# Half of the last stage's gate and up weights turned in the drain of the second cross attention

## The edit

The high and low weight tensors of the MLP are now the same memory as the cross attention's high and low fused query weights, allocated outside both. Four of the eight jobs of gate and up weights are turned in the cross attention's steps 64 to 66, into banks 0 to 3, once the last projection has read the fused weights and the last exponentials their banks. The low halves of these four are made by VectorE ahead of the last update of x. The last weight slice is scaled after step 63's softmax and after the last low half but one, and the last rounding of h goes ahead of it on VectorE and GpSimd. In the MLP two jobs are turned ahead of the first transpose of h and two behind it; all four are copied in the loop's step 1, and the first half of the first batch waits for none of them.

```diff
+def gate_up_job(k):
...
+    return k % (2 * EC) // EC, k % EC, k // (2 * EC)
...
+def job_source(weights, k, i):
...
+    w, c, half = gate_up_job(k)
+    at = w * EC * INTER + (4 * half + i) * EMBED + c * P
+    return weights[:, at:at + P]
...
+def job_target(split, k):
+    w, c, half = gate_up_job(k)
+    at = w * EC * INTER + c * INTER + half * 512
+    return split[:, at:at + 512]
...
-        wqk_split = [sbuf(f"{half}_wqk", [P, EC, HEADS * P], F32R) for half in ("high", "low")]
+        wqk_split = [part[:, :].rearrange("p (c n) -> p c n", c=EC) for part in split]
         wo_split = [sbuf(f"{half}_wo", [P, HEADS, EMBED], F32R) for half in ("high", "low")]
...
+                    if g == 0 and t == PAIRS:
+                        for part in range(3):
+                            round_h(t - 2, part)
                     if g == 0 and pair_there(t - 1):
                         round_slice(BOTH * (t - 1) + 1, 1)
...
-                    if g in (1, 2, 3) and pair_ahead(t - 2):
+                    if g in (1, 2, 3) and pair_ahead(t - 2) and t < PAIRS:
                         round_h(t - 2, g - 1)
...
+            def copy_late_weights(jobs):
+                act.wait_ge(q_filled, GROUPS * PAIRS)
+                for k in jobs:
+                    act.wait_ge(turned_filled, k + 1)
+                    act.activation(job_target(split[0], k), core.banks[k][:, :], ACT.Copy).then_inc(turned_high, 1)
...
+                    if i == GROUPS * PAIRS:
+                        copy_late_weights((0, 1))
+                    if i == GROUPS * PAIRS + 1:
+                        copy_late_weights((2, 3))
...
+            def make_low_late_weights():
+                for k in range(TURNED_EARLY):
+                    dve.wait_ge(turned_high, k + 1)
+                    dve.tensor_tensor(job_target(split[1], k), core.banks[k][:, :], job_target(split[0], k).bitcast(F32),
+                                      ALU.subtract).then_inc(turned_low, 1)
...
                         row_maxima(i, g % 2)
+                    if g == 0 and t == PAIRS:
+                        exponents_h(t - 2)
+                        rounder_h(t - 2)
                     if there(i - 2):
                         make_low_heads(i - 2, g % 2)
+                    if g == 0 and t == PAIRS:
+                        scale_slice(BOTH * (t - 1) + 1, 1)
                     if g == 5 and pair_ahead(t - 1):
                         shift_h(t - 1)
...
-                    if g == 0 and pair_ahead(t - 2):
+                    if g == 0 and pair_ahead(t - 2) and t < PAIRS:
                         exponents_h(t - 2)
-                    if g == 1 and pair_ahead(t - 2):
+                    if g == 1 and pair_ahead(t - 2) and t < PAIRS:
                         rounder_h(t - 2)
...
                         k = (g - 2) // 3
                         make_low_hT(BOTH * (t + 1) + k, 1 - s, k)
+                    if i == GROUPS * PAIRS + 2:
+                        make_low_late_weights()
                     if g in (2, 3) and pair_there(t - 1):
                         k = g - 2
                         update_x(BOTH * (t - 1) + k, t - 1, 1 - s, k)
-                    if g in (4, 7) and pair_there(t):
+                    if g in (4, 7) and pair_there(t) and (g, t) != (7, PAIRS - 1):
                         scale_slice(BOTH * t + g // 6, g // 6)
...
+            def turn_late_weights(jobs):
+                pe.wait_ge(slice_rounded, -(-2 * EC * INTER // SLICE))
+                pe.wait_ge(low_ready, BATCHES)
+                pe.wait_ge(probs_ready, GROUPS * PAIRS)
+                for k in jobs:
+                    for m in range(4):
+                        last = pe.transpose(core.banks[k][:, m * P:(m + 1) * P], job_source(to_quantise, k, m),
+                                            core.ident[:, :])
+                    last.then_inc(turned_filled, 1)
...
+                    if i == GROUPS * PAIRS:
+                        turn_late_weights((0, 1))
                     if there(i - 2):
                         add_output(i - 2, g2 % 2, p2, s2, g2)
                     if there(i - 1):
                         weigh_context(i - 1, g0 % 2, p0, s0, g0)
+                    if i == GROUPS * PAIRS:
+                        turn_late_weights((2, 3))
             pairs_in_turn(step)
...
-        weight_banks = [core.banks[k] for k in (5, 6, 1, 2, 3, 4, 7)]
+        weight_banks = [core.banks[k] for k in (5, 6, 7, 3)]
...
             fetch_h(0)
-            turned_to_sbuf(range(0, GATE_UP_JOBS))
 
             def step(t, s):
+                if isinstance(t, int) and t == 1:
+                    turned_to_sbuf(range(TURNED_EARLY, GATE_UP_JOBS))
                 for j in range(HALVES):
...
             left.dve(dve, LEFT_BY_PAIR)
-            for k in range(GATE_UP_JOBS):
-                dve.wait_ge(weights_ready, k + 1)
-                dve.tensor_tensor(split_at(1, k), weight_banks[k % 7][:, :], split_at(0, k).bitcast(F32), ALU.subtract)\
-                   .then_inc(weights_low, 1)
+            def make_low_weights():
+                for k in range(TURNED_EARLY, GATE_UP_JOBS):
+                    dve.wait_ge(weights_ready, k - TURNED_EARLY + 1)
+                    dve.tensor_tensor(job_target(split[1], k), weight_banks[k - TURNED_EARLY][:, :],
+                                      job_target(split[0], k).bitcast(F32), ALU.subtract).then_inc(weights_low, 1)
 
             def step(t, s):
-                if isinstance(t, int) and t == 0:
+                if isinstance(t, int) and t == 1:
+                    make_low_weights()
...
-            turn_weights(range(0, GATE_UP_JOBS))
...
+            turn_weights((4, 5))
...
             def step(t, s):
                 for j in range(HALVES):
-                    if isinstance(t, int) and t == 1:
-                        pe.wait_ge(weights_low, 2 * EC * (j + 1))
+                    if isinstance(t, int) and t == 1 and j == 1:
+                        pe.wait_ge(weights_low, GATE_UP_JOBS - TURNED_EARLY)
                     if batch_there(t - 1):
                         project(t - 1, j)
                     if batch_there(t - 2):
                         turn_inner(t - 2, s, j)
                 if isinstance(t, int) and t == 1:
-                    turn_weights(range(GATE_UP_JOBS, WEIGHT_JOBS))
+                    turn_down(range(GATE_UP_JOBS, WEIGHT_JOBS))
                 if batch_there(t):
                     turn_h(t)
+                if isinstance(t, int) and t == 0:
+                    turn_weights((6, 7))
                 if batch_there(t - 2):
                     if isinstance(t, int) and t == 2:
-                        pe.wait_ge(weights_ready, WEIGHT_JOBS)
+                        pe.wait_ge(weights_ready, WEIGHT_JOBS - TURNED_EARLY)
                     down(t - 2)
             batches(pe, step)
...
+            with nc.sbuf_tensor("quantised_h", [P, BATCHES * EMBED], F32) as quantised_h, \
+                    nc.sbuf_tensor("late_high", [P, 2 * EC * INTER], F32R) as late_high, \
+                    nc.sbuf_tensor("late_low", [P, 2 * EC * INTER], F32R) as late_low:
+                split = [late_high, late_low]
```

More of the change, by code:

```diff
@@ L1250, in pairs_in_turn, with masked_cross_attention @@
         step(t, t % 2)
-def masked_cross_attention(nc, core, dram, next_weights, quantised_h):
+INTER = 1024
+GATE_UP_JOBS, TURNED_EARLY = 2 * EC * INTER // 512, 4
+def gate_up_job(k):
[8 more added lines that the diff above has]
+    return split[:, at:at + 512]
+def masked_cross_attention(nc, core, dram, next_weights, quantised_h, split):
     HEADS, D = 16, P
@@ L1323, in masked_cross_attention @@
         keys_loaded = [sem(f"keys_loaded{s}") for s in range(2)]
+        turned_filled, turned_high, turned_low = sem("turned_filled"), sem("turned_high"), sem("turned_low")
         fused_filled, fused_high, fused_low = sem("fused_filled"), sem("fused_high"), sem("fused_low")
@@ L2558, in _, with mx_mlp @@
             batches(pe, step)
-def mx_mlp(nc, core, dram, out, quantised_h):
+def mx_mlp(nc, core, dram, out, quantised_h, split):
     n = 5
-    INTER = 1024
     TILES = INTER // P
     HALVES = INTER // 512
-    GATE_UP_JOBS, WEIGHT_JOBS = 2 * EC * INTER // 512, 3 * EC * INTER // 512
+    WEIGHT_JOBS = 3 * EC * INTER // 512
     SCALE_STEPS = 5
@@ L2574, in mx_mlp @@
         w_down = core.region[1 - n % 2][:, 0:EC * INTER].rearrange("p (i n) -> p i n", i=TILES)
-        split = [sbuf(f"{name}_weights", [P, 2 * EC * INTER], F32R) for name in ("high", "low")]
         w_gate, w_up = ([w[:, k * EC * INTER:(k + 1) * EC * INTER].rearrange("p (c n) -> p c n", c=EC) for w in split]
@@ L2604, in mx_mlp @@
         block = ctx.enter_context(nc.Block())
[L2606 to L2613, removed]
         def late(t):
@@ L2681, in turned_to_sbuf @@
                 for k in jobs:
-                    act.wait_ge(weights_filled, k + 1)
+                    act.wait_ge(weights_filled, k - TURNED_EARLY + 1)
```

(27 more changed lines are left out.)

## What the kernel has to compute

```python
def _L1_xattn_ref(text_hidden, vision_tokens, vision_mask, Wq, Wk, Wv, Wo):
    q, k, v = ...           # 16 query heads, 8 key and value heads, 128 wide
    scores = jnp.einsum('bhtd,bhsd->bhts', q, k) / scale
    scores = jnp.where(mask, scores, -jnp.inf)
    attn = jnp.nan_to_num(jax.nn.softmax(scores, axis=-1), nan=0.0)
    out = jnp.einsum('bhts,bhsd->bhtd', attn, v)
    return out.transpose(0, 2, 1, 3).reshape(B, T_text, N_HEADS * HEAD_DIM) @ Wo

def _mx_dequant(t):         # blocks of 32 along the last dimension
    scales = jnp.maximum(max_abs / 448.0, 1e-30)
    q = (blocks / scales[..., None]).astype(jnp.float8_e4m3fn).astype(jnp.float32)
    return (q * scales[..., None]).reshape(rows, feat)

def _L1_ffn_ref(x, gate_w, up_w, down_w):      # 256 -> 1024 -> 256
    gate = _mx_dequant(x2d) @ _mx_dequant(gate_w).T
    up = _mx_dequant(x2d) @ _mx_dequant(up_w).T
    h = jax.nn.silu(gate) * up
    return _mx_dequant(h) @ _mx_dequant(down_w).T

x = x + _L1_xattn_ref(_layernorm(x), ctx_1024, mask, ...)
x = x + _L1_ffn_ref(_layernorm(x), gate_w, up_w, down_w)
```

## Where the time went without the edit

| | |
|---|---|
| median of three runs | 1606.15 us |
| profiled execution, its own time | 1601.65 us |
| its span | 1599.8 us |
| TensorE busy | 1493.5 us (93%) |
| VectorE busy | 1034.3 us (65%) |
| ScalarE busy | 962.4 us (60%) |
| GpSimd busy | 724.0 us (45%) |
| granted TensorE clock, mean | 0.984 of full speed |
| last stage begins (first instruction) | 1407.35 us |

### One profiled run, no edit

How to read it: one execution, slowest core, us unless ns; L and a number is a source line. 1 busy time by engine, 2 the same in 40 slices (tenths; PEclk the granted TensorE clock), 3 DMA queues, 4 the chain that set the end, 5 groups by cost and what they waited for, 6 DMA issues and landing times. The chain is left out here.

```text
span 1599.8 us, 30144 instructions
## 1 busy us (share of the span) xinstructions
PE 1493.5 (93%) x10240; PEld 1216.6 (76%) x10240; DVE 1034.3 (65%) x2403; ACT 962.4 (60%) x2591; POOL 724.0 (45%) x876
## 2 busy tenths in 40 slices
PE   5999889999999999899997889899999999979998
PEld 2666568888888888688874555489999999867886
DVE  4676667777777777454446777655565666668876
ACT  2766567777777777332226777577777777632221
POOL 3666535555555555222333333113344443447775
PEclk9999999999999999899999999999999999999999
DMA  6000020000000000000012000020000000000000
GB/s 240 2 2 2 1 93 5 3 5 3 5 3 4 3 3 3 22 1 1 1 37 96 1 2 1 21 82 8 8 8 8 8 5 1 1 1 14 14 14 14
DMA packets 15609, 29.82 MB, mean 19 GB/s; under 512 B 1505, under 2 KB 12002, under 8 KB 14690
## 3 DMA queue, kind: packets, MB, share of 16 engines
q1 hardware_dynamic: 15458, 27.89, 4.8%
HBM read 25.79 MB, written 2.10 MB: 17 GB/s over the span
## 5 line engine op out<-in xcount | busy, mean ns | idle before, releaser
L1387 POOL TENSOR_TENSOR weights_even<-weights_even,cross_reciprocal 128x512 f32<-128x512 f32 x64 | 66.6, 1041 | 202.4 <-DVE cross_reciprocal L1606 202.4
L921 POOL TENSOR_TENSOR weights_odd_early<-weights_odd_early,cross_reciprocal 128x512 f32<-128x512 f32 x64 | 66.7, 1042 | 197.7 <-DVE cross_reciprocal L1059 197.7
L1466 ACT ACTIVATE weights_even<-bank,cross_shift 128x128 f32<-128x128 f32 x256 | 90.7, 367 | 79.8 <-DVE cross_shift L1598 79.8
L1122 PEld LDWEIGHTS bank<-ident,weights_odd_early 128*128 128x128 f32 x768 | 94.0, 141 | 45.4 <-issue 32.9
L1122 PE MATMUL bank<-ident,weights_odd_early 128*128 128x128 f32 x768 | 115.9, 274 | 3.0 <-DVE weights_odd_early L1042 2.4
L962 ACT ACTIVATE weights_odd_early<-bank,cross_shift,cross_q_rms 128x128 f32<-128x128 f32 x256 | 113.5, 455 | 2.2 <-DVE cross_shift L1036 2.2
L1848 POOL TENSOR_TENSOR mlp_low_inner<-mlp_inner,mlp_high_inner 128x512 fp32r<-128x512 f32 x36 | 48.8, 1354 | 130.4 <-ACT mlp_high_inner L1890 130.4
L2343 DVE TENSOR_REDUCE grouped_maxima<-bank 128x4 bf16<-128x512 f32 x128 | 82.3, 684 | 34.6 <-PE bank L2425 27.0
L1596 DVE TENSOR_REDUCE cross_maxima<-bank 128x4 f32<-128x512 f32 x64 | 44.1, 690 | 84.5 <-PE bank L1726 84.5
L401 POOL TENSOR_TENSOR causal_masked_maxima<-causal_maxima,causal_constants 128x512 bf16<-128x512 bf16 x64 | 67.1, 1070 | 55.9 <-DVE causal_maxima L546 55.9
L955 ACT ACTIVATE weights_odd_early<-bank 128x512 f32<-128x512 f32 x64 | 38.3, 599 | 86.9 <-PE bank L1122 86.9
(11 more groups left out here) (349 smaller groups left out, 5292.7 us busy)
## 6 DMA issues: line engine op xcount, KB each, us to landing
weights_odd_early<-in_weights SPq DMA_DIRECT2D x2, 3072.0 KB, 15.2
weights_even<-in_weights SPq DMA_DIRECT2D x2, 2560.0 KB, 11.7
weights_even<-in_weights SPq DMA_DIRECT2D x2, 1732.0 KB, 8.8
weights_odd_late<-in_weights SPq DMA_DIRECT2D x2, 1536.0 KB, 9.5
x<-in_x SPq DMA_DIRECT2D x4, 512.0 KB, 8.0
out<-mx_result SPq DMA_DIRECT2D x16, 128.0 KB, 1.7
weights_even<-in_weights SPq DMA_DIRECT2D x2, 512.0 KB, 5.7
cross_context<-in_context SPq DMA_DIRECT2D x16, 64.0 KB, 1.8
```

Of the source, the lines that this page charges most:

```text
L921: pool.tensor_tensor(probs[x], probs[x], reciprocal[x][:, :].unsqueeze(2).to_broadcast([P, PER, P]), ALU.mult).then_inc(probs_divided, 1)
L1122: last = pe.transpose(bank[:, j * P:(j + 1) * P], source, core.ident[:, :])
L1387: pool.tensor_tensor(probs[x], probs[x], reciprocal[x][:, :].unsqueeze(2).to_broadcast([P, JOBS, P]), ALU.mult).then_inc(probs_divided, 1)
L1466: last = act.activation(probs[x][:, j, :], bank_scores[x][:, j * P:(j + 1) * P], ACT.Exp, scale=SCALE, bias=shift[x][:, j:j + 1], accum_ou ...
```

## Measured

About level: a run takes 0.48% less time than it did.

The changed kernel takes 1595.24 us (median of 19 runs, 1592.41 to 1602.90), the kernel before 1604.04 us beside it (19 runs, 1600.79 to 1606.83): a ratio of 0.9952, 95% interval 0.9943 to 0.9960, or 7.7 us less (6.4 to 9.1); the medians themselves lie 8.8 us apart. A second comparison, made later, gave 0.9968 (0.9954 to 0.9983), or 5.1 us less (2.7 to 7.4), with medians 5.6 us apart.

The account below looks back on a forecast made before the run. The prediction took a chain of waits, not one engine, to bound the kernel there. 0.9 us in the drain and 4.3 us at the last stage's start make 5.2 us saved; forecast 1600.0 us, range 1594.0 to 1604.5 us.

Parts of the forecast that it names:

- the two likeliest cases: Whole kernel's time: within 0.5% of before, chance 0.62, and faster by over 0.5%, chance 0.33.
- the new lead: Start of the last stage: first projection about 3.2 us after the stage's first transpose, 4.3 us sooner.
- The two jobs turned behind h's transposes: Last stage's start: two more jobs turned beside the making of h's high and low half (0.4 + 0.4 us).
- The other copies and low halves: Last stage: four copies of 0.60 us and four low halves of 0.69 us end about 6 us after its first transpose.
- the second half: First batch of the last stage: copies and low halves end before the first half's 12 matmuls, so it hardly waits.
- The drain: End of the second cross attention: the new order and early turning end the stage about 0.9 us earlier.
- VectorE's x update: End of the drain: VectorE becomes last, its update of 0.75 us ending at 1406.1 us; GpSimd ends near 1404 us.
- VectorE's four low halves: Drain, ahead of the x update: 0.69 us each, from about 1402.6 us to 1405.4 us.
- the way feared to 1610 us: Drain's added work (2.7 + 2.4 + 2.8 us) all on its chain against 4.3 saved, no earlier barrier; slower by over 0.5%: 0.05.
- One step of the drain: Exponents and rounding of h go first, 0.8 us come back; two jobs of transposes (1.3 us) take about 0.6 us of it.
- the granted clock of 0.66: First projection in the last stage, 1415 to 1420 us: this clock was taken to stay so.
- The loop behind: Last stage's loop after its start: taken as unchanged, no time gained or lost.

## Review

### Why the prediction was right, and which terms were off

The prediction was 1600.0 us, from 1594.0 to 1604.5, with 5.2 us saved: 0.9 in the drain of the cross attention, 4.3 in the start of the last stage, nothing lost behind. Measured were 1595.24 us and 7.7 us less (6.4 to 9.1), in a second comparison 5.1 us less (2.7 to 7.4). The time lies in the range, near its low end; the ratio is 0.48% below one, with an interval from 0.40 to 0.57%, on the border of the two likeliest cases that were named (within 0.5%, and faster by more). The measured time is 4.8 us lower than forecast. Of these, 2.1 us do not come from the change: the forecast lay 6.15 us below the median of three runs of the kernel before, 1606.15 us, and the median of all 19 is 1604.04 us.

**The main cause** of the gain is that the last stage's first projection no longer stands behind the turning of all its gate and up weights: it starts 2.23 us after the stage's first instruction instead of 7.55 us, 5.3 us sooner. The prediction had this mechanism, and 3.2 us for the new lead, counted from the stage's first transpose; there it was 2.21 us. The term was mis-sized by 1.0 us. Its parts were 1.3 us for two jobs of transposes, then 0.4 us each for h's transposes, its high half and its low half. They add up to 2.5 us, and nothing was named for the other 0.7 us. In the trace h's transposes start 0.90 us after the first transpose, the high half after 1.32, the low half after 1.73 and the projection after 2.21 us: the two jobs took 0.4 us less, and the 0.7 us did not exist. The two jobs turned behind h's transposes (1.04 us) cost nothing, as foreseen, since TensorE does them while ScalarE and VectorE make h's halves. The other copies and low halves ended 5.0 us after the stage's first transpose (about 6 foreseen), and the second half hardly waited, as foreseen.

Both parts of the change are needed. With four of the jobs merely moved behind h's transposes, and none turned early, the lead was 5.35 us; with four turned early and the other four still ahead of h, 4.25 us.

**The drain.** Predicted was 0.9 us, by x being ready 10.8 us after the last reciprocal of the cross attention; measured were 10.39 us, and the stage's end moved from 12.05 to 10.69 us after it, 1.4 us. GpSimd's last rounding of h had been the end, and VectorE's x update became it, as foreseen. The difference is mostly in VectorE's four low halves, 2.47 us where 2.8 us were counted. With the order alone changed and nothing turned early the drain was 10.16 us, and with everything but the order 12.04 us, so the order gives 1.4 to 1.9 us and the turning takes 0.5 us back. The added work of TensorE, ScalarE and VectorE did not land on the chain in full, which was the way feared to 1610 us.

One step of the drain was right in number and wrong in cause. The last low half but one was to come 0.8 us sooner, and two jobs of transposes in TensorE's gap were to take 0.6 us of that. It came 0.78 us sooner and the last one 0.20 us sooner, so about 0.6 us were lost. But TensorE lost nothing: the high half ahead of the last low half was itself ready 0.77 us sooner. What took the time was VectorE, whose scaling of the last weight slice now runs beside GpSimd's rounding of h (1.22 us for an operation that took 0.56 us without GpSimd beside it). With the order alone changed and no transposes there, the last low half came at the same point, 6.64 us after the reciprocal against 6.65.

**The clock.** I took the granted clock of 0.66 in the first projection (TensorE at 1.2 GHz for a part of that stretch, 2.4 at its best) to stay so. It did not belong there: in a second trace of the kernel before the same stretch had 1.00, and the first batch's 24 matmuls took 5.55 us and not 7.16; after the change they took 5.76 us in both traces. In the first trace of after the dip stood in the second batch and moved no result. This term of 1.6 us is a matter of the single execution, and so is the last batch (9.78 or 10.85 us in two traces of the kernel before). The Trainium skill, "TensorE: Matmul & The Clock Gate", section "What's actually happening", says that the number of slow matmuls differs between runs of the same kernel; these two traces agree.

The turning of the weights had a dip of another kind, which the prediction did not see. In both traces of the kernel before the 32 transposes took 5.35 us, with a granted clock of 0.54 over 3 us in their middle, behind 2.78 us without work on TensorE; the prediction's 0.167 us for a transpose is from there. With the order of the drain alone changed, TensorE had been idle for 1.11 us, the clock was 1.00, and the same 32 transposes took 3.68 us, 0.115 us each. The lead was then 6.69 us, so up to 0.9 us of the 5.3 us may be had from the clock alone. With the whole change the clock is 1.00 in this stretch in both traces. With everything but the new order it is 1.00 too, though TensorE had been idle for 2.77 us, so that idle time alone does not decide it; what else does was not tried.

**The loop behind** was taken as unchanged, and is not. The steps between two batches' transposes of h, most of them 10.06 or 10.42 us before, were mostly 10.16 or 10.26 us after. From the first batch's result to the last but one's it is 145.1 and 145.0 us in the two traces of after, against 144.1 us in both of before: 1.0 us given back. Of the partial kernels, the two whose weights lie in the shared memory have 145.0 us and the two others 144.0 and 144.1 us, so this loss comes with the shared tensors (or the early turning, which both of these have too) and not with the order of the drain or with what is moved behind h.

The sum, with the clock at 1.00 in the first projection of both: 25.17 us (12.05 + 7.57 + 5.55) became 18.68 us (10.69 + 2.23 + 5.76), 6.5 us; less 1.0 us in the loop, 5.5 us or 0.34%. Against the faster trace of before, the reciprocal to the last result is only 4.4 us shorter, as its last batch happened to take 1.1 to 1.2 us less than after; against the slower one it is 7.1 us shorter, with the 1.6 us of the clock in the first projection. The second comparison (0.17 to 0.46%) holds the 0.34%. The first (0.40 to 0.57%) lies above.

**The times at an equal clock.** The mean granted clock of each execution is on record for the partial kernels, for both sets of the changed kernel, and for the kernel before in every comparison but the first. Within a kernel the time falls by about 0.77 us when that clock is 0.001 higher, and lines with this one slope leave a scatter of 1.1 us around them. An estimate from it, at a clock of 0.983: the kernel before 1602.1 us and the changed kernel beside it 1597.1 us, 5.0 us less (give or take 0.8), near the 5.5 us of the sum. In the same way the kernel with only the new order of the drain is 1.2 us faster than the kernel before, the one with only four jobs moved behind h 2.2, the whole change with the old order 2.7, and the whole change with no job moved behind h 2.9 us, each give or take 0.7. The raw comparisons gave 0.0, 2.4, 1.9 and 3.0 us, and the traces, against the faster trace of before, 0.5, 2.6, 3.4 and 2.7 us. So at an equal clock the order alone pays too; its executions had a mean clock of 0.981 against 0.983, and whether the order brings that about is not shown. The runs of the kernel before in the first comparison have no clock on record, so what made that comparison larger stays open.

### What to carry to other kernels

When a stage opens with preparations, look at what its first real instruction needs, not at how long the preparations take. Half of them can go into the drain of the stage before, where engines wait for one another, and half behind the first inputs; each alone took 2.2 to 3.3 us off the lead, both together 5.3 us. The engine that ends a drain may be one whose work has nothing to do with the result (here a rounding on GpSimd that the next stage needed later), and a new order of independent work moved it by 1.9 us with no work added. An operation's time that is read from a stretch of low clock is no price for it elsewhere (0.167 us for a transpose that takes 0.115 us at full clock). And a single trace of each kernel is not enough to price a step of a few microseconds, when a stretch of low clock in one of them is worth 1.6 us: take intervals from a common event, repeat the trace of the kernel before, and compare times at an equal mean clock where that is known.

### What the runs showed of the hardware

The same matmul, which streams 512 columns of weights, takes a little longer when they lie in the tensors that both stages share than it did from the tensors before. The tile view of the low weights' matmuls in the loop (count, then duration in ns as min/median/max, first and last start us, form), of before and its second trace:

```profile
L2813 PE MATMUL bank<-mx_low_weights,mx_high_hT x104: 387/389/397, 1451.8 to 1580.6; 128*128 128x512 f32 x104
```

```profile
L2813 PE MATMUL bank<-mx_low_weights,mx_high_hT x104: 387/389/398, 1450.4 to 1579.2; 128*128 128x512 f32 x104
```

and of after and its second trace:

```profile
L2868 PE MATMUL bank<-late_low,mx_high_hT x105: 391/394/400, 1444.6 to 1581.9; 128*128 128x512 f32 x105
```

```profile
L2868 PE MATMUL bank<-late_low,mx_high_hT x104: 392/394/400, 1445.6 to 1575.4; 128*128 128x512 f32 x104
```

389 ns became 394 ns, with the minimum from 387 to 391 or 392; from the start of one such matmul to the next it was 227 ns and became 232 ns. All four traces with the shared tensors show it, and none of the four traces without them. 24 matmuls of 4 to 5 ns are 0.1 us in a batch, which is the step from 10.06 to 10.16 us. So most of the 1.0 us that the loop lost is a cost of the shared memory, or of what was placed with it. Whether it is the address of the weights, of h or of something else was not tried.

VectorE operations that read 128x384 or 128x512 values in single precision took about twice as long or more beside a GpSimd operation: 1.22 us instead of 0.56 us, and 1.15 us instead of 0.41 us, with the same figures in the kernel that has only the new order. Not all do: the low half of the heads, which reads from PSUM, took 0.69 us beside a GpSimd operation and 0.69 us without one.
